# Reordering the prologue and the last pair of a gated cross-attention and feed-forward kernel

## The diff under test

The steps of the prologue and of the last pair come in another order, with more identity transposes at the start. Wk and Wq are loaded so that a transposed tile already has its final order, so one copy by each engine replaces two. The raw key and value weights lie where the queries will be written. In the last pair the norm's application (T0, T1) is done by DVE instead of POOL, and the three blocks D0 to D2 are dequantised later.

```diff
 PRO_STEPS = """
-    H2 i8 v0 v1 v2 i2 H3 l V2 a V3 k0 k1 H0 H1 k2 V0 q0 q1 z K0 q2 y q3 Z K1 q4 q5 K2 q6 q7 Q0.0 q8 o6 Q0.1 q9 o7 Q0.2 o8 q10
-    Q1.0 S8 q11 o9 E8 Q1.1 o10 o11 V1 R8 n o0 o1 b Q1.2 o2 o3 S9 o4 o5 t E9""".split()
+    i10 l a k0 i6 H2 H3 H0 H1 k1 i8 z K0 k2 y Z q0 K1 q1 K2 q2 Q0.0 v0 Q0.1 v1 q3 Q0.2 v2 q4 Q1.0 S8 q5 q6 E8 Q1.1
+    q7 V0 R8 Q1.2 q8 q9 o6 o7 V1 n q10 o8 q11 o9 S9 V2 E9 o10 o11 o0 o1 V3 b o2 o3 t o4 o5""".split()
 LAST_STEPS = """
-    V0 N0 R1 V1 D0 V2 N1 V3
-    P0 Q2.0 S2 E2 R2 O0 P1 F0 Q2.1
-    Q2.2 S3 D1 O1 E3 Y0 R3 W0 T0
-    P2 Q3.0 Q3.1 Q3.2 S4 D2 O2 E4 Y1 R4 T1
+    N0 V0 R1 V1 N1 V2 V3
+    P0 Q2.0 S2 T0 E2 R2 O0 P1 F0 Q2.1
+    Q2.2 S3 O1 E3 Y0 R3 W0
+    P2 Q3.0 Q3.1 Q3.2 S4 O2 T1 E4 Y1 R4
     P3 X0 X1 S5 O3 E5 Y2 R5 X2 X3
-    P4 S6 E6 R6 g0 O4 Y3 W1
-    P5 S7 E7 R7 u0 O5 Y4
-    P6 N2 g1 O6 Y5 W2 P7 T2 u1 h0 O7 w0 m0 Y6 X4 G h1 w1 X5 Y7 U m1 W3""".split()
+    P4 S6 E6 R6 g0 D0 O4 Y3 W1
+    P5 j2 S7 E7 R7 u0 D1 O5 Y4 N2
+    P6 D2 g1 O6 Y5 W2 P7 T2 u1 h0 O7 w0 m0 Y6 X4 G h1 w1 X5 Y7 U m1 W3""".split()
-WARM_UP = 8
+WARM_UP = 14
...
 # SP: order of the first loads
-            sp.dma_start(xin[:, 2], ctx[0]).then_inc(ctx_first, 16)
-            sp.dma_start(wv_raw[:], Wv.rearrange("(p t) d -> p t d", t=QT)).then_inc(wv_in, 16)
-            sp.dma_start(xin[:, 3], ctx[1]).then_inc(ctx_in, 16)
+            def load_wk(j):
+                sp.dma_start(wk_raw[0:HD, j], Wk[j * HD:(j + 1) * HD]).then_inc(wk_in[j], 16)
+                sp.dma_start(wk_raw[HD:P, j], Wk[QT * HD + j * TAIL:QT * HD + (j + 1) * TAIL]).then_inc(wk_in[j], 16)
             for m in range(2):
                 sp.dma_start(xin[:, m], x[m]).then_inc(x_first[m], 16)
-            sp.dma_start(wk_raw[:], Wk.rearrange("(p t) d -> p t d", t=QT)).then_inc(wk_in, 16)
+            load_wk(0)
+            sp.dma_start(xin[:, 2], ctx[0]).then_inc(ctx_first, 16)
+            sp.dma_start(xin[:, 3], ctx[1]).then_inc(ctx_in, 16)
+            load_wk(1)
+            load_wk(2)
...
             for kv in range(KV):
-                sp.dma_start(wq_raw[:, kv * QT:(kv + 1) * QT], rows.rearrange("(p t) d -> p t d", t=QT)).then_inc(wq_in[kv], 16)
+                sp.dma_start(dst[0:HD], rows[0:QT * HD].rearrange("(j p) d -> p j d", p=HD)).then_inc(wq_in[kv], 16)
+                sp.dma_start(dst[HD:P], rows[QT * HD:].rearrange("(j p) d -> p j d", p=TAIL)).then_inc(wq_in[kv], 16)
+                if kv == 0:
+                    sp.dma_start(wv_raw[:], Wv.rearrange("(j p) d -> p j d", p=P)).then_inc(wv_in, 16)
...
 # SP, last pair: loads of the feed-forward weights
+                    sp.wait_ge(w_out, 16 * FIRST_BLOCK[i])
+                    sp.wait_ge(ring_full, ring.done("Q3.2"))
+                    load_d(0)
+                    load_d(1)
+                    load_gu(2)
                 for g in range(FIRST_BLOCK[i], FIRST_BLOCK[i] + BLOCKS_IN[i]):
                     store_block(g)
+                    if last and g == FIRST_BLOCK[i]:
+                        load_gu(3)
                 if last:
-                    sp.wait_ge(w_out, 16 * BLOCKS)
-                    sp.wait_ge(ring_full, ring.done("Q3.2"))
-                    load_d(0)
-                    load_d(1)
-                    load_gu(2)
-                    load_gu(3)
                     load_d(2)
...
 # ACT (DVE alike, with a subtraction): evacuation of a weight tile
-                    elif job[0] in "kq":
-                        wT, (g, t) = wkT if job[0] == "k" else wqT, divmod(int(job[1:]), QT)
-                        act.wait_ge(ring_full, done)
-                        tile = by_head(ring_bank(bank))
-                        nc.scalar.activation(tail_cols(wT, HIGH, g, t), tile[:, :, QT], ACT.Copy)
-                        nc.scalar.activation(heads_cols(wT, HIGH, g, t), tile[:, :, 0:QT], ACT.Copy).then_inc(ring_high, 1)
+                    elif job[0] in "kvq":
+                        dst, t = {"k": wkT, "v": wvT, "q": wqT}[job[0]], int(job[1:])
+                        high(done, bank, dst[:, HIGH, :, t * P:(t + 1) * P], shape=by_chunk)
...
 # PE: what a product of the prologue waits for
-                        needs.append("k2")
-                    if steps is PRO_STEPS and job[0] == "V":
-                        needs += [f"H{job[1]}"] if job == "V2" else ["v2", f"H{job[1]}"]
+                        needs.append(f"k{job[1]}")
                     if steps is PRO_STEPS and job[0] == "Q":
-                        needs.append(f"q{int(job[1]) * QT + QT - 1}")
+                        needs.append(f"q{int(job[1]) * QT + int(job[3])}")
```

More of the change, by code:

```diff
@@ L241, in build @@
         with ExitStack() as before:
-            to_kT = 2 * DC * (HEADS + 2 * KV) * HD + 2 * DC * 4 * P + 4 * D
-            sbuf(before, "room_before_kT", [P, to_kT])
+            to_qT0 = (2 * DC * (HEADS + 2 * KV) * HD + 2 * DC * 4 * P + 4 * D + 2 * (QT + 1) * 512)
+            sbuf(before, "room_before_qT0", [P, to_qT0])
             wk_raw = sbuf(before, "wk_raw", [P, QT, D])
+            sbuf(before, "room_of_q3T0", [P, 4 * TOK])
             wv_raw = sbuf(before, "wv_raw", [P, QT, D])
-            to_pT = 2 * 512 + 4 * (QT + 1) * 2 * TOK + 2 * GROUP * 256
-            sbuf(before, "room_before_pT", [P, to_pT])
+            sbuf(before, "room_before_pT", [P, 4 * TOK + 2 * GROUP * 256])
             wo_raw = sbuf(before, "wo_raw", [P, DC, HEADS * HD])
@@ L285, in build @@
         wv_in, wo_in = sem("wv_in"), sem("wo_in")
-        wk_in = sem("wk_in")
+        wk_in = [sem(f"wk_in{j}") for j in range(QT)]
         wq_in = [sem(f"wq_in{kv}") for kv in range(KV)]
@@ L346, in x2T_cols @@
             return x2T[m // 4][:, part, :, m % 4 * P:(m % 4 + 1) * P]
[L349 to L365, removed]
         def wo_packed(kv):
@@ L395, in _ @@
             for kv in range(KV):
-                rows = Wq[kv * GROUP * HD:(kv + 1) * GROUP * HD]
-                sp.dma_start(wq_raw[:, kv * QT:(kv + 1) * QT], rows.rearrange("(p t) d -> p t d", t=QT)).then_inc(wq_in[kv], 16)
+                rows, dst = Wq[kv * GROUP * HD:(kv + 1) * GROUP * HD], wq_raw[:, kv * QT:(kv + 1) * QT]
+                sp.dma_start(dst[0:HD], rows[0:QT * HD].rearrange("(j p) d -> p j d", p=HD)).then_inc(wq_in[kv], 16)
+                sp.dma_start(dst[HD:P], rows[QT * HD:].rearrange("(j p) d -> p j d", p=TAIL)).then_inc(wq_in[kv], 16)
+                if kv == 0:
+                    sp.dma_start(wv_raw[:], Wv.rearrange("(j p) d -> p j d", p=P)).then_inc(wv_in, 16)
             sp.dma_start(wo_raw[:], Wo.rearrange("(b p) e -> p b e", p=P)).then_inc(wo_in, 16)
@@ L523, in _ @@
             load_res(0)
+            sp.wait_ge(w_out, 16 * BLOCKS)
             for n in range(GU_EARLY, NT):
@@ L557, in ffn_power @@
                 nc.gpsimd.tensor_tensor(out=rstd[:, cols], in0=veps[:, cols], in1=neg_half[:, cols], op=ALU.pow).then_inc(f_rstd, 1)
[L559 to L564, removed]
             def carry():
@@ L622, in follow @@
                         g = FIRST_BLOCK[i] + n
-                        if g + 1 < BLOCKS:
+                        if g + 1 < BLOCKS and f"j{n + 1}" not in steps_of(i):
                             gather(g + 1)
                         rescale(g)
+                    elif step[0] == "j":
+                        gather(FIRST_BLOCK[i] + n)
                     elif step in ("L", "n"):
@@ L631, in follow @@
                         ffn_power(n)
-                    elif step in ("T0", "T1"):
-                        ffn_apply(n)
             pool.wait_ge(wo_in, 16)
@@ L667, in _ @@
             by_chunk = (("p (c n) -> p c n",), {"c": DC})
-            by_row = (("p (t n) -> p t n",), {"t": QT})
             def x_high(m):
@@ L706, in evacuate @@
                     elif job[0] == "V":
-                        high(done, bank, v_part(HIGH, int(job[1])), KV * HD, shape=by_row)
+                        high(done, bank, v_sb[:, HIGH, int(job[1])], KV * HD)
                     elif job[0] == "Q":
@@ L722, in evacuate @@
                         nc.scalar.activation(oT[0:HD, b, HIGH], o[:, 0:QT], ACT.Copy).then_inc(ring_high, 1)
-                    elif job[0] == "v":
-                        high(done, bank, wvT[:, HIGH, :, int(job[1:]) * P:(int(job[1:]) + 1) * P], shape=by_chunk)
-                    elif job[0] in "kq":
-                        wT, (g, t) = wkT if job[0] == "k" else wqT, divmod(int(job[1:]), QT)
-                        act.wait_ge(ring_full, done)
-                        tile = by_head(ring_bank(bank))
-                        nc.scalar.activation(tail_cols(wT, HIGH, g, t), tile[:, :, QT], ACT.Copy)
-                        nc.scalar.activation(heads_cols(wT, HIGH, g, t), tile[:, :, 0:QT], ACT.Copy).then_inc(ring_high, 1)
+                    elif job[0] in "kvq":
+                        dst, t = {"k": wkT, "v": wvT, "q": wqT}[job[0]], int(job[1:])
+                        high(done, bank, dst[:, HIGH, :, t * P:(t + 1) * P], shape=by_chunk)
                     else:
```

(12 more changed lines are left out.)

## The program it belongs to

```python
# 8 batches of x (128 x 512) and ctx (128 x 512); 16 heads of 96 in 4 groups that share keys and values
def xattn(latents, context, Wq, Wk, Wv, Wo):
    hidden = jnp.concatenate([context, latents], axis=1)
    q = latents @ Wq.T;  k = hidden @ Wk.T;  v = hidden @ Wv.T
    attn = softmax(einsum(q, k) / sqrt(96));  return einsum(attn, v) @ Wo.T
def ffn(xf):                        # gate, up, down: 4-bit, packed by 8, 512 -> 1376 -> 512
    return (silu(xf @ Wg) * (xf @ Wu)) @ Wd
x = x + tanh(g_xattn) * xattn(layernorm(x), ctx, ...)
x = x + tanh(g_ffn) * ffn(layernorm(x), ...)
```

## The kernel as it stood

| what | value |
|---|---|
| time, median of 3 (lowest to highest) | 548.9 us (548.69 to 549.24) |
| the profiled execution: its time, its span | 549.68 us, 547.9 us |
| PE busy | 534.7 us, 98% of the span |
| DVE, ACT, POOL busy | 359.0, 270.9, 154.2 us |
| granted PE clock | 0.999 of full speed |
| chain that ended last, by engine | PE 84%, DVE 9%, ACT 3%, POOL 2% |

### Profiler output for the unedited kernel

The page is one execution under the profiler, slowest core; times in us unless marked ns, Lnnn a source line. Parts: engine busy times, 40 slices in busy tenths (PEclk is TensorE's granted clock), DMA queues, the critical chain, the costliest instruction groups (busy, mean ns, idle before and its releaser), DMA issues.

```text
span 547.9 us, 8405 instructions
## 1 busy us (share of the span) xinstructions
PE 534.7 (98%) x3059; PEld 462.9 (84%) x3059; DVE 359.0 (66%) x710; ACT 270.9 (49%) x727; POOL 154.2 (28%) x217
## 2 busy tenths in 40 slices
PE   8999999999999999999999998999999999999997
PEld 8788898879988989988889886888888878888885
DVE  4698799887799977699876898578443422121123
ACT  3576777645677655677654476556332321111110
POOL 1013645633545623535512558110000000000000
PEclk9999999999999999999999999999999999999999
DMA  8925948877957875748736935322643103100001
GB/s 335 354 100 218 335 161 284 275 261 214 316 187 268 273 234 194 247 141 248 236 133 202 343 114 168 115 77 101 190 117 103 35 0 114 41 1 0 1 0 77
DMA packets 41925, 93.28 MB, mean 170 GB/s; under 512 B 4824, under 2 KB 15082, under 8 KB 41886
## 3 DMA queue, kind: packets, MB, share of 16 engines
q1 hardware_dynamic: 31982, 53.83, 29.0%
q10 hardware_dynamic: 6048, 22.02, 12.6%
q0 software_dynamic: 3856, 16.91, 9.2%
HBM read 73.75 MB, written 19.07 MB: 169 GB/s over the span
## 4 chain that ended last, share of the span: by engine, by line
PE 84%; DVE 9%; ACT 3%; POOL 2%; issue 1%; DVEq 0%; ACTq 0%; POOLq 0%
PE ps_ring L1162 19%; PE ps_ring L1133 12%; PE ps_ring L1273 11%; PE ps_scores L1133 10%; PE ps_ring L1260 7%; PE ps_scores L1240 7%; PE ps_pt L1313 5%; PE ps_ring L1313 5%; PE ps_pt L1248 4%; ACT probs L737 1%; PE ps_ring L1219 1%; PE ps_ring L1201 1%; DVE negmax L993 1%; POOL x1n L563 1%; DVE v_sb L846 1%
## 5 line engine op out<-in xcount | busy, mean ns | idle before, releaser
L574 POOL TENSOR_SCALAR probs<-probs,rsums 128x256 f32<-128x256 f32 x128 | 61.8, 496 | 60.0 <-DVE rsums L998 60.0
L1162 PE MATMUL ps_ring<-hT,wqT 128*128 128x256 f32 x576 | 76.3, 286 | 0.0
L1162 PEld LDWEIGHTS ps_ring<-hT,wqT 128*128 128x128 f32 x576 | 71.7, 191 | 1.5 <-DVE wqT L986 0.5
L1273 PE MATMUL ps_ring<-woT,oT 128*128 128x512 f32 x288 | 72.5, 396 | 0.2 <-DVE oT L1008 0.2
L737 ACT ACTIVATE probs<-ps_scores,negmax 128x256 f32<-128x256 f32 x128 | 58.6, 470 | 27.3 <-DVE negmax L993 27.2
L1133 PE MATMUL ps_ring<-x2T,wgu 128*128 128x512 f32 (+1 forms) x288 | 67.9, 390 | 0.0
L1273 PEld LDWEIGHTS ps_ring<-woT,oT 128*128 128x128 f32 x288 | 53.6, 188 | 13.3 <-DVE oT L1008 0.6
L611 POOL TENSOR_TENSOR dq_q<-dq_q,dq_t 128x688 f32<-128x688 f32 (+2 forms) x27 | 41.2, 1524 | 82.8 <-DVE dq_q L908 82.7
L1133 PEld LDWEIGHTS ps_ring<-x2T,wgu 128*128 128x128 f32 (+1 forms) x288 | 53.2, 186 | 11.7
L1133 PE MATMUL ps_scores<-x2T,wgu 128*128 128x512 f32 (+1 forms) x240 | 56.4, 390 | 0.0
L1133 PEld LDWEIGHTS ps_scores<-x2T,wgu 128*128 128x128 f32 (+1 forms) x240 | 44.3, 185 | 10.0
(11 more groups left out here) (126 smaller groups left out, 933.7 us busy)
## 6 DMA issues: line engine op xcount, KB each, us to landing
woT<-wo_scratch ACTq DMA_DIRECT2D x42, 512.0 KB, 5.1
wo_scratch<-woT SPq DMA_DIRECT2D x12, 512.0 KB, 3.6
wgu_scratch<-dq_q SPq DMA_DIRECT2D x16, 344.0 KB, 3.9
st_gu<-wgu_scratch SPq DMA_DIRECT2D x20, 256.0 KB, 5.0
wq_raw<-in_L_xattn_Wq_dram SPq DMA_DIRECT2D x4, 768.0 KB, 8.2
wo_raw<-in_L_xattn_Wo_dram SPq DMA_DIRECT2D x1, 3072.0 KB, 18.1
dq_q<-_L_ffn_gate_qweight_dram SPq DMA_DIRECT2D x8, 344.0 KB, 5.7
dq_q<-in_L_ffn_up_qweight_dram SPq DMA_DIRECT2D x8, 344.0 KB, 4.5
```

Source lines behind the costliest of these rows:

```text
L574: op = nc.gpsimd.tensor_scalar(probs[:, u % 2, h], probs[:, u % 2, h], rsums[:, u % 2, h:h + 1], 1.0, ALU.mult, ALU.mult)
L1162: op = nc.tensor.matmul(dst, stationary(a, c), moving(b, c), start=(c == 0 and n == 0), stop=(c == DC - 1 and n == len(PASSES) - 1))
L1273: op = nc.tensor.matmul(bank, oT[:, u % 2, pa, j], woT[u // 2 % 2][:, j, pb], start=(j == 0 and n == 0), stop=(j == QT - 1 and n == len(PA ...
```

## On the chip

Change in run time: +0.29%.

| what | before | after |
|---|---|---|
| time, median (lowest to highest), 17 executions each | 549.07 us (548.22 to 549.67) | 550.25 us (549.32 to 552.21) |
| ratio to before, 95% interval | | 1.0029 (1.0022 to 1.0037) |
| profiled execution: time, span | 549.68 us, 547.9 us | 549.35 us, 547.5 us |
| granted PE clock over the profiled execution | 0.999 | 0.999 |

The kernel became 0.29% slower; the forecast was 0.7% faster. The profiled execution of after is one of its fastest. The granted clock, averaged over each of the 17 executions, sorts them: five at 0.999 (their mean time is 549.49 us), six at 0.996 to 0.997 (550.27 us), six at 0.993 to 0.994 (551.93 us); the mean of the 17 executions of before is 549.02 us. So there are two questions: why nothing is gained even at full clock, and what lowers the clock.

What follows compares the result with a forecast made beforehand. TensorE, busy 98% of the span, was taken as the bound, so only its gaps and filler count. Gains of 0.4 us (prologue) and 2.9 us (last pair), plus some 0.3 us of smaller gaps, gave 545.3 us, range 543.4 to 547.4.

Steps and rivals of the forecast that it cites:

- The first key product starts at about 12 us: Prologue: with fillers and copies ahead of it, the key product starts at 12 instead of 20.01 us; 0.9 us lost.
- 8.9 us of moved work: Prologue: three value products (2.18 us each) and six weight tiles (0.40 us each) now come after the first key product.
- The waits in the prologue: Prologue: the woT wait of 1.2 us and the exponentials wait of 0.6 us can go; net gain 0.4 us.
- The price: Prologue: 0.5 us allowed for the last output tiles, which follow closely on stores into the same buffer.
- a value product to cover four weight copies: Prologue: a value product covers four weight copies, a reason given why the 1.2 us woT wait can go.
- the prologue's gain reaches the first pair: Prologue into first pair: its net 0.4 us is counted in full in the 3.3 us sum.
- In the last pair the waits of 1.4 us: Last pair: the longest wait, 1.4 us before the first attention product, and the 1.8 us wait for x1n go.
- Dequantisation moved later costs about 0.3 us of small waits: Last pair: the later dequantisation should cost about 0.3 us of small waits, leaving a net gain of 2.9 us.
- The sum of durations is the time: Whole kernel: gains of 0.4 us (prologue) and 2.9 us (last pair) sum to 3.3 us, with some 0.3 us smaller gaps.
- The way to slower: Key product only near 15 us, output tiles wait 2 us, dequantisation stalls late steps: about 550.5 us; slower 0.06.

## Afterwards

### Why the prediction was wrong

The main cause of the measured loss is two new waits of PE, made by the order of steps on ACT and DVE: 1.89 us before the last value product of the prologue and 2.84 us before the seventh attention product of the last pair. Their own length eats what the change gains elsewhere: the five executions of 17 at full clock took 549.49 us on average, against 549.02 before. The other 12 had a lower mean clock and took 550.0 to 552.2 us. Traces in which only one of the two waits was mended show the clock at a half for about 3 us at the other one, which cost 1.5 us (prologue) and 1.3 us (last pair) there. With both orders mended the kernel took 546.68 us against 549.15 us before (ratio 0.9951, 0.9937 to 0.9964). With the waits left but PE given filler transposes to do in them, the kernel equalled the one before (ratio 1.0006, 0.9996 to 1.0015).

- *The first key product starts at about 12 us, and 0.9 us is lost ahead of it in all.* The start was right: 11.94 us. The 0.9 us also counts 8.9 us of moved work behind it, which was not measured by itself.
- *The waits in the prologue (1.2 us for output weight tiles, 0.6 us for exponentials) go, at the price of 0.5 us for output tiles that follow closely on their stores; net gain 0.4 us.* This step failed. The wait for exponentials went, but a wait for an output weight tile came back as 1.89 us before the last value product, with 0.45 and 0.29 us at a weight tile and a product ahead of it, and the prologue ended 1.66 us later than before. The price was looked for at the wrong engine: no store held ACT there. Four output tiles stood behind 1.8 us of exponentials in ACT's order, and PE could not reuse the bank of the first. With the exponentials moved behind those tiles that wait was 0, and the prologue ended at 55.43 us instead of 57.30. The forecast took a value product to cover four weight copies; it does only if ACT does nothing else in that time.
- *Implied by the net gain: the prologue's gain reaches the first pair.* Even with that wait gone, the second transposed probabilities came at 62.08 us, against 62.03 before: POOL's normalisation, which follows a gather, then ends last. In the trace of after the gather starts at 60.35 us and the normalisation runs from 61.63 to 63.46. That the gather is what delays it is read from POOL's order and was not tried.
- *In the last pair the waits of 1.4 us (first attention product) and 1.8 us (the second layer norm's application) go.* Right: both are gone, and so are a further 0.6 us of small ones; PE had no wait from 300 to 340 us, where it had stood still for 3.75 us before.
- *Dequantisation moved later costs about 0.3 us of small waits.* This step failed too, and it is the term that was most mis-sized: the late steps cost one wait of 2.84 us. DVE's order was not followed step by step. The new list puts the layer norm's last statistics, 1.67 us on DVE, ahead of DVE's part of the seventh transposed probabilities; the forecast had no term for that, and with these statistics put back behind it the wait was 1.19 us. The 1.19 us that stay are only argued: the later dequantisation held the sixth output on DVE by 0.26 us at most, but beside its multiplication on POOL a weight split on DVE took 2.36 us instead of 1.21, which made the maximum of the last scores, ACT's exponentials and all behind them late.
- *The sum of durations is the time.* The clock was not in the sum at all. With only the last pair's wait shortened, the clock still fell to 0.50 behind the wait in the prologue; with only that one removed, it fell to 0.50 at the one in the last pair, so each wait does it by itself. The Trainium skill, "TensorE: Matmul & The Clock Gate", section "HAM oscillation — how this bites in real kernels", says that waits between bursts of matmuls send the array back to half its clock, so that the next burst starts slow; the windows of 0.50 at both waits agree, though the waits of its example are about 3 to 5 us and these were 1.89 and 2.85 us. It is not in every execution: five of the 17 kept 0.999.
- *The way to slower: the key product only near 15 us, output tiles that wait 2 us for stores, late steps stalled by dequantisation, together 550.5 us.* The measured 550.25 us lies beside that figure by luck. The key product came at 11.94 us and no wait for a store was seen; only the stall of the late steps came about, in part through the statistics, and the rest of the time went to ACT's order and the clock.

With both orders mended the gain was 2.5 us, where 3.6 us had been forecast. By the traces the prologue lost 0.4 us instead of gaining 0.4; where the last 0.3 us went stays open.

### What to carry to other kernels

When work is moved in a list that every engine follows in order, cost it on each engine's own queue: look for the piece of work whose input is ready but which now stands behind the moved one, not for free time on average. Here that piece was DVE's copy behind 1.67 us of statistics, and ACT's copies behind 1.8 us of exponentials. A wait of PE can cost more than its length, in some executions and not in others, so compare several executions with their granted clock beside them and do not judge by one trace, whose span here was 0.4 us shorter than before while the median was 1.2 us longer. Where a wait cannot be removed, transposes that only fill time can keep the clock up: here 16 and 24 of them, put into the two waits, kept all of 11 executions at 0.998 or more.

### What the runs showed of the hardware that was not expected

- A PE wait of 1.89 us was followed by a clock of 0.50 (1.2 of 2.4 GHz) for about 3 us, and one of 2.85 us by the same, but not in every execution: of the kernels with one such wait left, 9 of 12 and 6 of 12 executions (the wait of 1.89 us) and 9 of 12 (that of 2.85 us) had a lower mean clock, and the place was seen in one trace each. Which length is harmless can't be read from these runs: with waits of 1.2 and 1.6 us left, five executions of five stayed at 0.998 or more, and the kernel before, with a wait of 1.79 us in the last pair, did so in 42 of 44.
- At the start of the program the identity transposes took 0.22 us each (24 from 1.52 to 6.70 us) though the granted clock reads 1.00 there; the 16 put into the prologue's wait took 0.12 us each (1.91 us), and the six from 7.38 us on 0.11 us each. The granted clock of the profile does not show the slow start.
- DVE's split of a 128x1024 weight tile, both of whose inputs lie in SBUF, took 2.36 us (at 347.31 us in after) while POOL multiplied a dequantised block (from 347.28 us, 1.30 us) and 1.21 us in the trace of before (at 350.35 us), where POOL did not. The Trainium skill, "GPSIMD Engine Reference", section "1. Specifications", says that POOL shares its SBUF interfaces with VectorE, with contention where a DVE instruction has two SBUF inputs; the two durations fit that, but that POOL is the cause was not tried.
